# Attention in eight equal groups a head, with maximum tiles between single score tiles

**Trace summary.** How to read it: one execution, slowest core, us unless ns; L and a number is a source line. 1 busy time by engine, 2 the same in 40 slices (tenths; PEclk the granted TensorE clock), 3 DMA queues, 4 the chain that set the end, 5 groups by cost and what they waited for, 6 DMA issues and landing times. The chain is left out here.

```text
span 3979.4 us, 46537 instructions
## 1 busy us (share of the span) xinstructions
PE 3778.9 (95%) x16630; PEld 2398.8 (60%) x16630; DVE 2084.1 (52%) x4371; ACT 1428.7 (36%) x2612; POOL 116.2 (3%) x114
## 2 busy tenths in 40 slices
PE   5799989999999999999999999979969999999998
PEld 2677765555555555555555555537758878788775
DVE  4444438766766676667666766714632222222222
ACT  0121113555555555555555555544421111111111
POOL 0000000000000000000000000000000000000000
PEclk8899987999999999999999999999979999999998
DMA  5233231222112121221202211026564344343432
GB/s 170 87 119 103 91 121 33 65 54 55 40 47 65 45 65 35 52 63 46 65 22 65 59 50 43 26 79 228 211 208 122 120 128 130 120 124 121 125 108 78
DMA packets 237542, 356.69 MB, mean 90 GB/s; under 512 B 117923, under 2 KB 128163, under 8 KB 223686
## 3 DMA queue, kind: packets, MB, share of 16 engines
q1 hardware_dynamic: 237118, 354.57, 30.0%
q10 hardware_dynamic: 264, 0.05, 0.0%
HBM read 243.50 MB, written 109.89 MB: 89 GB/s over the span
## 5 line engine op out<-in xcount | busy, mean ns | idle before, releaser
L1092 DVE TENSOR_REDUCE max_parts<-shared 128x1 f32<-128x512 f32 x2048 | 1253.2, 682 | 563.7 <-PE shared L964 563.7
L898 ACT ACTIVATE probs<-scoresT 128x512 f32<-128x512 f32 x2048 | 1070.6, 610 | 769.5 <-PE scoresT L944 740.7
L956 PE MATMUL av<-probs,v_stat 128*64 128x512 f32 x4096 | 949.2, 600 | 0.0
L944 PE MATMUL scoresT<-q_stack,k_stack 110*128 110x512 f32 x2048 | 759.4, 422 | 2.4 <-ACT probs L898 2.3
L964 PE MATMUL shared<-k_stack,q_stack 108*128 108x512 f32 x2048 | 715.0, 412 | 2.2 <-DVE basis_step L1080 1.9
L944 PEld LDWEIGHTS scoresT<-q_stack,k_stack 110*128 110x128 f32 x2048 | 383.9, 188 | 455.6 <-issue 258.0
L956 PEld LDWEIGHTS av<-probs,v_stat 128*64 128x64 f32 x4096 | 265.6, 136 | 485.6 <-issue 401.4
L964 PEld LDWEIGHTS shared<-k_stack,q_stack 108*128 108x128 f32 x2048 | 396.7, 194 | 71.9 <-DVE max_parts L1092 24.1
L1789 DVE CAST hid_hi<-hid 128x512 fp32r<-128x512 f32 x144 | 62.9, 437 | 712.7 <-ACT hid L1633 712.7
L1758 PE MATMUL acc<-hid_hi,w_ring 128*128 128x512 f32 x1296 | 417.0, 393 | 10.5 <-DMA w_ring<-w_lo_scratch 10.4
L1633 ACT ACTIVATE hid<-hid_ps,b_fc 128x512 f32<-128x512 f32 x144 | 99.2, 689 | 837.8 <-PE hid_ps L1691 837.8
(11 more groups left out here) (251 smaller groups left out, 2798.0 us busy)
## 6 DMA issues: line engine op xcount, KB each, us to landing
w_ring<-w_hi_scratch SPq DMA_DIRECT2D x144, 288.0 KB, 2.6
w_ring<-w_lo_scratch SPq DMA_DIRECT2D x144, 256.0 KB, 3.3
q_stack<-q_hi_scratch SPq DMA_DIRECT2D x64, 288.0 KB
k_stack<-k_hi_scratch SPq DMA_DIRECT2D x64, 288.0 KB
x_blk<-in_x SPq DMA_DIRECT2D x9, 1152.0 KB, 6.8
w_part<-in_L_cond_w_fc SPq DMA_DIRECT2D x32, 324.0 KB, 4.3
w_hi_scratch<-w_part_hi SPq DMA_DIRECT2D x32, 324.0 KB, 5.1
w_lo_scratch<-w_part_lo SPq DMA_DIRECT2D x32, 324.0 KB, 5.1
```

Source lines behind the costliest of these rows:

```text
L898: act.activation(pr[i % RING][:, x * 512:(x + 1) * 512], sc[(2 * i + x) % SCORES][:, :], ACT.Exp, scale=SCALE).then_inc(exp_done, 1)
L944: pe.matmul(sc[i % SCORES][:, :], k[u][0:STK + 2, m * P:(m + 1) * P], q[u][0:STK + 2, x * 512:(x + 1) * 512], start=True, stop=True).then_ ...
L956: last = pe.matmul(av[x * VW:(x + 1) * VW, :], vst[n % 2][:, m, :], pr[i % RING][:, x * 512:(x + 1) * 512], start=(m == 0), stop=(m == KT ...
L1092: dve.tensor_reduce(mxp[:, qt, kc:kc + 1], bk[:, :], op=ALU.max, axis=AX.X).then_inc(use_free, 1)
```

**Old kernel.**

| what | value |
|---|---|
| time, median of 3 runs | 3980.58 us (3975.89 to 3989.65) |
| profiled execution, its time and its span | 3981.16 us, 3979.4 us |
| TensorE busy, whole span | 3778.9 us (95%) |
| VectorE, ScalarE busy | 2084.1 us (52%), 1428.7 us (36%) |
| 800 to 1200 us: TensorE, VectorE, ScalarE busy of 400 us | 400.00, 279.02, 218.32; granted clock 1.00 |
| 2000 to 2400 us: the same | 400.00, 279.05, 218.62; granted clock 1.00 |
| score tile L944, maximum tile L964, product L956: mean of one | 422, 412, 600 ns |
| VectorE's reduction of a maximum tile L1092: mean of one | 682 ns |
| ScalarE's exponential L898: mean of one | 610 ns |

**Computes.**

```python
qkv = (x @ w_qkv + b_qkv).reshape(b, n, 3, H, HD)
scores = jnp.einsum('bhnd,bhmd->bhnm', q, k) * HD ** (-0.5)
attn = jax.nn.softmax(scores, axis=-1)
out = jnp.einsum('bhnm,bhmd->bhnd', attn, v)
```

**Change tried.** The ten groups a head of 3, 3, 3, 3, 4, 3, 3, 3, 3, 4 slots become eight of 4. Each group gets 8 maximum tiles. BETWEEN, the number of items issued ahead of each score tile, no longer puts them in pairs. The probability ring has 8 buffers in place of 7. The places of lu and out are moved to the new groups; the row is in group 6 of 8 (before 8 of 10), so the opening computes 16 maximum tiles of head 1 in place of 13.

```diff
-RING = 7
-GROUPS = (3, 3, 3, 3, 4) * NQB
+RING = 8
+GROUPS = (4, 4, 4, 4) * NQB
 STARTS = tuple(sum(GROUPS[:p]) for p in range(len(GROUPS)))
 PHASES = len(GROUPS)
 LEAD = 2
-MAX_IN = (7, 6, 7, 5, 8, 7, 6, 5, 5, 8)
-LU_AT = {3: 0, 7: 1}
-OUT_AT = {1: 1, 6: 0}
+MAX_IN = (8, 8, 8, 8, 8, 8, 8, 8)
+LU_AT = {2: 0, 7: 1}
+OUT_AT = {1: 1, 5: 0}
 ROW_AT = PHASES - LEAD
...
-BETWEEN = (0, 2, 0, 2, 0, 1, 1, 1)
+BETWEEN = (0, 1, 1, 2, 1, 1, 1, 1)
```

**Estimate beforehand.** The prediction took TensorE to bound the kernel: 18 to 22 us saved at group edges, against 18 us lost to changes of kind and about 1 us in the opening, cancel. It gave 3980 us, range 3962 to 4000 us.

**Effect.** Run time stayed within half a per cent, down by 0.39%.

The changed kernel takes 3967.38 us (median of 8 runs, 3963.59 to 3973.44) beside 3981.65 us for the kernel before on the same chips (8 runs, 3975.89 to 3989.65): ratio 0.9961, 95% interval 0.995 to 0.9972. That is 14.3 us less. The profiled execution has a span of 3965.4 us (before 3979.4 us).

The account below looks back on a forecast made before the run.

Parts of the forecast that it names:

- TensorE bounds the stage, and only the order of its instructions counts: Attention stage, 800 to 2400 us: TensorE busy without a gap, so time moves only by its new order's costs.
- Two groups fewer a head save 18 to 22 us: Edges between tiles and the probability-times-V product: 0.28 to 0.35 us each, two groups fewer a head, 32 heads.
- Each change of kind between score and maximum tiles costs 0.015 us, 18 us in all: Order of tiles within groups: alternating tiles slower than paired, 75 changes a head become 112, 18 us lost.
- More probability buffers give room to an engine that is not the limit: Probability ring: more buffers help only an engine other than TensorE, which sets the time; no saving was given.
- The way to slower, 22 us: Ninth item in five of eight groups waits 0.14 us for the fifth maximum tile's bank: 4003 us; slower by over 0.3%: 0.22.
- Three more maximum tiles in the opening cost 1 us: Opening, where VectorE sets the pace: three more maximum tiles add about 1 us.
- the forecast of no change: Whole kernel: saved and added terms cancel, 3980 us; within 0.3% was given 0.55.

**Why the prediction was right on the range and wrong on the sum.**

The main cause of the measured 14.3 us: eight groups a head in place of ten save 20.4 us at the edges of the groups, while the new order exchanges one wait of TensorE's weight loads for another, 18.2 us for ScalarE against 24.1 us for VectorE. Runs that take one wait away at a time separate the three: one halves each exponential (so that ScalarE frees the banks of the score tiles sooner), one halves each reduction of a maximum tile (so that VectorE frees the shared banks sooner). Per head, in the middle of the attention stage:

| step | us a head | difference | times 32 heads |
|---|---|---|---|
| kernel before | 63.19 | | |
| the same with the exponentials halved: no score tile waits for ScalarE | 62.62 | -0.570 | -18.2 |
| eight groups, new order, with the reductions halved: no bank waits at all | 61.98 | -0.637 | -20.4 |
| the changed kernel: bank waits for VectorE come in | 62.73 | +0.753 | +24.1 |

The second step changes the number of groups and the order of tiles together, but once no bank was waited for, the order made no difference: 0.2332 and 0.2340 us a score and a maximum tile in pairs, 0.2336 and 0.2346 us alternating. The sum is -0.454 us a head, 14.5 us over 32 heads, and the changed kernel measured 14.3 us less. That the two agree so well is chance: in the profiled executions the attention stage is 12.1 us shorter, because only 29 of the heads are even and the ends give back 1.1 us, and 1.9 us more lie ahead of it, where the code is the same. The halved exponentials leave the changed kernel's head at 62.75 us and the halved reductions leave the old one's at 63.15 us, so neither wait is in the other kernel to any amount that counts.

- **TensorE bounds the stage, and only the order of its instructions counts: right.** It is busy for all of 800 to 2400 us in both kernels. But "busy for all of it" hid waits that cost 0.570 us a head before and 0.753 us after, because a matmul whose weights come late shows no idle time.
- **Two groups fewer a head save 18 to 22 us: right.** Between the two kernels without bank waits, ten groups against eight, 0.637 us a head or 20.4 us went, 0.32 us for each group. The Trainium skill, TensorEngine Tiling (Array Packing), Key Properties, says that a change of tiling mode drains TensorE. The trace agrees as far as it goes: the score tiles are 110 by 128 and the product's weights 128 by 64, and the tile on either side of the change takes 0.32 to 0.34 us where one within a group takes 0.234 us; that a drain is the reason, no run here shows.
- **Each change of kind between score and maximum tiles costs 0.015 us, 18 us in all: wrong, and this is the step that failed.** The kernel before with the new order of tiles alone has more changes of kind, and it took 62.90 us a head and 3974.09 us, faster and not slower. The forecast read the price from six alternating tiles late in a group, 0.245 us each. Of these the maximum tiles took 0.23 to 0.24 us and the score tiles 0.24 to 0.27 us: the weight load of a late score tile waited 0.19 us for ScalarE's exponential three tiles earlier, 24 times a head. The forecast looked for waits on the matmuls alone; on the weight loads the trace of the kernel before had them, 86.6 us in 19 heads. In a group of four the score tiles stood at places 0, 3, 4, 7, 8, 10, 12, 14 of 16, and now stand at 0, 2, 4, 7, 9, 11, 13, 15: from the fifth on each comes one place later, 0.234 us more for ScalarE, and all 456 waits in 19 heads are gone. With the exponentials halved and the old order kept, a head fell by 0.570 us, 18.2 us over 32 heads. So taking these waits away gave, where the forecast had the new order take. The old pairs put back into the changed kernel brought the waits back and cost 0.14 us a head (3973.31 us).
- **More probability buffers give room to an engine that is not the limit: neither shown nor refuted.** The ring was not varied by itself; eight buffers hold two whole groups of four, as seven held a group of three and one of four. Between 1000 and 2200 us ScalarE's exponentials waited for score tiles (407.0 us before, 429.8 after), and no wait for a probability buffer shows in either trace.
- **The way to slower, 22 us: it came true, and it was left out of the sum.** Five of the eight groups have a ninth item (lu, out or the row) behind their eight maximum tiles, and the forecast had it wait for VectorE to free the bank of the fifth. By the same move that helped ScalarE the last four maximum tiles of a group come one place earlier (places 8, 10, 12, 14 in place of 9, 11, 13, 15), and the ninth item follows eight maximum tiles where it followed five or six. The runs put both waits together at 0.753 us a head, 24.1 us. From the first score tile to the product, a group with a ninth item is 0.126 us longer than with the reductions halved, where the forecast had 0.14 us; the three others are 0.042 us longer, for the last maximum tile alone, which the forecast did not have. That 0.126 lies so near 0.14 is luck. The forecast had the bank free 3.81 us after the first maximum tile starts, with one reduction every 0.682 us, and TensorE there after 3.67 us. But the reductions overlap and start 0.60 us apart, the ninth item's weight load starts after 3.57 us, and without waits TensorE would be there after 3.51 us; the rest of the delay is that loads which start late no longer run ahead of their matmuls.
- **Three more maximum tiles in the opening cost 1 us: right.** Up to the first row it takes 40.7 us in both kernels; behind that row nine maximum tiles take 5.41 us where six took 3.62 us, 1.8 us more. The three no longer stand between score tiles, at about 0.234 us each, so 1.1 us are left, by estimate. The ends of the stage as a whole cost 1.1 us.

So the forecast of no change was too high by 13 us because a gain of 18 us was booked as a loss of 18 us, and a loss of 24 us was not booked at all. The measured time lay within the range given because these two errors, 36 and 24 us, largely cancel, and that is luck.

The Trainium skill, TensorE: Matmul & The Clock Gate, Step-by-step: what each phase is for, says that weight loads are pulled ahead of running matmuls. The trace agrees: within a group a load starts about one matmul ahead of its own (in the changed kernel the load at 1622.17 us belongs to the score tile that starts at 1622.40 us). That fits the small price of the waits for ScalarE in the kernel before: idle times of 0.19 us, 86.6 us in 19 heads, cost 19 x 0.570 = 10.8 us.

**What to carry to other kernels.**

When one engine runs its instructions back to back, compare the spacing of like instructions place by place before giving a slow one a price of its own, and look for waits on the weight loads too: a load that waits for a bank delays the next matmul without any idle time on the matmul's row. Where two consumers of PSUM share one order of tiles, moving a tile later for one can move another earlier for the other: here ScalarE gained one place and VectorE lost one, so both buffers' chains have to be followed through the new order. Taking a wait away by halving the work of the engine that is waited for, in both kernels, separates such terms, if they are read from an even head in the middle: the total moved by other amounts too (halved reductions shortened the opening by 14.1 us, halved exponentials the last head by 8.0 us).

**What the runs showed of the hardware that was not expected.**

Alternating matmuls of two kinds, 110 by 128 and 108 by 128 weights, is as fast as repeating one: 0.2332 to 0.2346 us a tile in paired or alternating order, once no bank was waited for (granted clock 1.00). Going to a product with weights of 128 by 64 and back costs 0.32 us (0.637 us a head for two such changes fewer). And the engine's busy time says nothing on either: 400.00 of 400 us from 1200 to 1600 us in both kernels, while the score tiles issued from 1000 to 2200 us went from 1216 to 1224. VectorE's reductions are 0.68 us long each and start 0.60 us apart.
